# Early-fusion transformer on one core: routing in fewer, wider steps, and the projection bank read first

### Which function is being tuned?

```python
h = concatenate([tokens(x), txt], axis=1)                   # 16 x 165 x 256
h = h + L0_attn(layernorm(h))                               # causal, 16 heads of 16
h = h + L0_ffn(layernorm(h))                                # rank 64, gelu
h = h + L1_attn(layernorm(h))                               # not causal
h = h + L1_ffn(layernorm(h))

# in L1_attn
per_step = (xa @ rh_w + rh_b)[..., 0]
radius = clip(per_step / 100.0, 0.5, 2.0)                   # scales cos and sin of q and k
qn, kn = ln(rotary(q)), ln(rotary(k))                       # normalised for each head
attn = softmax(qn @ kn^T / 4)

# L1_ffn
router_logits = einsum('bsd,de->bse', x, gate_w)
top_logits, top_idx = top_k(router_logits, 2)
top_w = softmax(top_logits)
y = the sum over both choices of top_w * (silu(x @ w1[e]) @ w2[e])
```

### What was edited?

In the second attention, radius and gate columns are read out of `ps_m` before the two rotation products read `ps_qk`. In both attentions, in a slot with two input tiles, VectorE reads out the first one's projection right after the second maxima of the quarter; before, this stood behind the head sums, the low half, the copies and three head steps. TensorE does the value matmuls of group 0 before the transpose of the second input tile and not behind it. In routing, the running sum over the experts' block counts is one multiplication by a loaded triangle and one reduction in place of a memset and eight dependent additions; slot, block and lane numbers of both choices are worked out together; the lane marks of the second choice are written in three parts, each with its own signal to TensorE; and the last steps are interleaved. The triangle is one more load among the late ones, with its count raised from 28 to 29 in the waits on them.

```diff
@@ -167,6 +167,7 @@
         valid = sb("valid", [128, NT])
         block_no = sb("block_no", [128, NBK])
         lane_no = sb("lane_no", [128, BK])
+        below = sb("below", [128, (NE + 1) * NE])
         choice_1 = sb("choice_1", [128, 2, NT])
         spare_1 = sb("spare_1", [128, NBK])
 
...
@@ -784,9 +785,9 @@
                     doubled(t)
 
                 def projected(t):
-                    rotated(t)
                     if not causal:
                         radius(t)
+                    rotated(t)
 
                 def slot(s, i):
                     ins, outs, mids, done = in_tiles(s), out_tiles(s), mid_tiles(s), tiles_upto(s - 1)
@@ -811,6 +812,8 @@
                             split(outs[0])
                         if has(s + 1):
                             maxes(s + 1, 1)
+                        if two_in and not alone(s):
+                            projected(ins[0])
                         if not causal:
                             for t in late(s - 1):
                                 sums(t)
@@ -825,7 +828,7 @@
                         if two_out or not outs:
                             head_step(s, 1)
                         head_step(s, 2)
-                        if two_in or alone(s):
+                        if alone(s):
                             for t in ins[0:1]:
                                 projected(t)
                         head_step(s, 3)
@@ -1157,10 +1160,10 @@
                         if two_out or alone(s):
                             for t in outs[0:1]:
                                 k_turned(t)
+                        if has(s):
+                            weighted(s, 0)
                         if two_in and not alone(s):
                             x_turned(ins[1])
-                        if has(s):
-                            weighted(s, 0)
                     elif i == 2:
                         if has(s):
                             scores_T(s, 2)
@@ -1368,7 +1371,9 @@
                 xr = sb("xhat_r", [128, NT, D], to=e)
                 lg = sb("lg", [128, NT, NE], to=e)
                 val = sb("val", [128, NT, NE], to=e)
-                hot = [sb(f"hot{i}", [128, NT, NE], to=e) for i in range(2)]
+                hots = sb("hots", [128, 2, NT, NE], to=e)
+                hot = [hots[:, i, :, :] for i in range(2)]
+                below_b = sb("below_b", [128, NE + 1, NE], to=e)
                 taken = sb("taken", [128, NT + 1, NE], BF16, to=e)
                 best = [sb(f"best{i}", [128, NT], to=e) for i in range(2)]
                 idx = sb("idx", [128, NT], to=e)
@@ -1379,8 +1384,8 @@
                 before = sb("before", [1, NBK, NE], to=e)
                 expert_f = sb("expert_f", [1, NBK], to=e)
                 weight = [sb(f"weight{i}", [128, NT], to=e) for i in range(2)]
-                slot_i = sb("slot_i", [128, NT], I32, to=e)
-                part_i = sb("part_i", [128, NT], I32, to=e)
+                slot_i, part_i, rest_i = [sb(n, [128, 2, NT], I32, to=e) for n in ("slot_i", "part_i", "rest_i")]
+                place, part, rest = [sb(n, [128, 2, NT], to=e) for n in ("place", "part", "rest")]
                 in_block = sb("in_block", [128, NT, NBK], to=e)
 
                 in_lane = [xT[:, i, :].rearrange("p (t l) -> p t l", l=BK) for i in range(2)]
@@ -1389,6 +1394,7 @@
                 xhat_ready, diff_done, exp_done = sem("xhat_ready_r", e), sem("diff_done", e), sem("exp_done_r", e)
                 taken_set, taken_ready, ranks_done = sem("taken_set", e), sem("taken_ready", e), sem("ranks_done", e)
                 marks_ready, lanes_done, rows_written = sem("marks_ready", e), sem("lanes_done", e), sem("rows_written", e)
+                LANE_PARTS = (((0, NT),), ((0, 7), (7, 14), (14, NT)))
                 lanes = ps_m[:, 0:2 * NBK].rearrange("p (w j) -> p w j", w=2)
                 ranks = ps_qk[:, 0:(NT + 1) * NE].rearrange("p (t x) -> p t x", x=NE)
                 with nc.Block() as block:
@@ -1434,10 +1440,9 @@
                         link(nc.vector.tensor_scalar(n_i[:, :], ranks[:, NT, :], float(BK - 1), None, ALU.add))
                         link(nc.vector.tensor_scalar(n_i[:, :], n_i[:, :], BK.bit_length() - 1, None, ALU.logical_shift_right))
                         link(nc.vector.tensor_copy(blocks[:, :], n_i[:, :]))
-                        link(nc.vector.memset(first_block[:, 0:1], 0.0))
-                        for x in range(NE):
-                            link(nc.vector.tensor_tensor(first_block[:, x + 1:x + 2], first_block[:, x:x + 1], blocks[:, x:x + 1], ALU.add))
-
+                        link(nc.vector.tensor_tensor(below_b[:, :, :], below[:, :].rearrange("p (x y) -> p x y", y=NE),
+                                                     blocks[:, :].unsqueeze(1).to_broadcast([128, NE + 1, NE]), ALU.mult))
+                        link(nc.vector.tensor_reduce(first_block[:, :], below_b[:, :, :], AX.X, ALU.add))
                         link(nc.vector.scalar_tensor_tensor(out=val[:, :, :], in0=first_block[:, 0:NE].unsqueeze(1).to_broadcast(full), scalar=float(BK),
                                                             in1=ranks[:, 0:NT, :], op0=ALU.mult, op1=ALU.add))
 
@@ -1445,21 +1450,22 @@
                         marked = [128, NT, NBK]
 
                         def on_blocks(x):
-                            return x[:, :].unsqueeze(2).to_broadcast(marked)
-
+                            return x.unsqueeze(2).to_broadcast(marked)
+
+                        link(nc.vector.tensor_tensor(hots[:, :, :, :], hots[:, :, :, :], val[:, :, :].unsqueeze(1).to_broadcast([128, 2, NT, NE]), ALU.mult))
+                        link(nc.vector.tensor_reduce(place[:, :, :], hots[:, :, :, :], AX.X, ALU.add))
+                        link(nc.vector.tensor_copy(slot_i[:, :, :], place[:, :, :]))
+                        link.count(nc.vector.tensor_scalar(part_i[:, :, :], slot_i[:, :, :], BK.bit_length() - 1, None, ALU.logical_shift_right))
+                        link(nc.vector.tensor_scalar(rest_i[:, :, :], slot_i[:, :, :], BK - 1, None, ALU.bitwise_and))
+                        link.count(nc.vector.tensor_copy(part[:, :, :], part_i[:, :, :]))
+                        link(nc.vector.tensor_copy(rest[:, :, :], rest_i[:, :, :]))
                         for i in range(2):
-                            link(nc.vector.tensor_tensor(hot[i][:, :, :], hot[i][:, :, :], val[:, :, :], ALU.mult))
-                            link(nc.vector.tensor_reduce(idx[:, :], hot[i][:, :, :], AX.X, ALU.add))
-                            link(nc.vector.tensor_copy(slot_i[:, :], idx[:, :]))
-                            link(nc.vector.tensor_scalar(part_i[:, :], slot_i[:, :], BK.bit_length() - 1, None, ALU.logical_shift_right))
-                            link(nc.vector.tensor_copy(idx[:, :], part_i[:, :]))
-                            link(nc.vector.tensor_tensor(in_block[:, :, :], on_blocks(idx), block_no[:, :].unsqueeze(1).to_broadcast(marked), ALU.is_equal))
+                            link(nc.vector.tensor_tensor(in_block[:, :, :], on_blocks(part[:, i, :]), block_no[:, :].unsqueeze(1).to_broadcast(marked), ALU.is_equal))
                             nc.vector.tensor_tensor(marks[i][:, :, 0, :], in_block[:, :, :], on_blocks(choice_1[:, i, :]), ALU.mult)
-                            nc.vector.tensor_tensor(marks[i][:, :, 1, :], in_block[:, :, :], on_blocks(weight[i]), ALU.mult)
-                            link(nc.vector.tensor_scalar(part_i[:, :], slot_i[:, :], BK - 1, None, ALU.bitwise_and))
-                            link(nc.vector.tensor_copy(idx[:, :], part_i[:, :]))
-                            nc.vector.tensor_tensor(in_lane[i][:, :, :], idx[:, :].unsqueeze(2).to_broadcast([128, NT, BK]),
-                                                    lane_no[:, :].unsqueeze(1).to_broadcast([128, NT, BK]), ALU.is_equal).then_inc(marks_ready, 1)
+                            link(nc.vector.tensor_tensor(marks[i][:, :, 1, :], in_block[:, :, :], on_blocks(weight[i][:, :]), ALU.mult))
+                            for lo, hi in LANE_PARTS[i]:
+                                nc.vector.tensor_tensor(in_lane[i][:, lo:hi, :], rest[:, i, lo:hi].unsqueeze(2).to_broadcast([128, hi - lo, BK]),
+                                                        lane_no[:, :].unsqueeze(1).to_broadcast([128, hi - lo, BK]), ALU.is_equal).then_inc(marks_ready, 1)
 
                         link(nc.vector.tensor_tensor(before[:, :, :], first_block[0:1, 1:NE + 1].unsqueeze(1).to_broadcast([1, NBK, NE]),
                                                      block_no[0:1, :].unsqueeze(2).to_broadcast([1, NBK, NE]), ALU.is_le))
@@ -1468,12 +1474,12 @@
                         link(nc.vector.tensor_copy(block_expert[:, :], expert_f[:, :]))
 
                         dve.wait_ge(lanes_done, 1)
+                        link.count(nc.vector.tensor_scalar(lane_row[:, :], lanes[:, 0, :], 1.0, -1.0, ALU.max, ALU.add))
```

(13 more changed lines are left out.)

### What did one profiled run look like?

How to read it: one execution, slowest core, us unless ns; L and a number is a source line. 1 busy time by engine, 2 the same in 40 slices (tenths; PEclk the granted TensorE clock), 3 DMA queues, 4 the chain that set the end, 5 groups by cost and what they waited for, 6 DMA issues and landing times. The chain is left out here.

```text
span 1095.3 us, 26530 instructions
## 1 busy us (share of the span) xinstructions
PE 926.9 (85%) x10691; PEld 605.5 (55%) x10692; DVE 668.0 (61%) x1652; ACT 388.0 (35%) x664; POOL 223.6 (20%) x233
## 2 busy tenths in 40 slices
PE   6378999999978997787989898989973799999990
PEld 4145666666653333365666565666653566666660
DVE  2467677676774678789687678686649122222225
ACT  1044455555422333343444344444313222222210
POOL 1012400100000012231121131221000344444430
PEclk9689999999997997899999899999995899999995
DMA  8120000000000000000000000000009111111218
GB/s 285 58 84 2 3 2 4 2 3 3 2 3 0 1 1 1 1 2 1 2 2 2 1 2 1 2 2 2 2 18 388 40 62 63 62 63 62 67 49 301
DMA packets 26817, 45.20 MB, mean 41 GB/s; under 512 B 6387, under 2 KB 16840, under 8 KB 26712
## 3 DMA queue, kind: packets, MB, share of 16 engines
q1 hardware_dynamic: 14268, 21.84, 5.8%
q0 software_dynamic: 4704, 12.85, 3.7%
q10 hardware_dynamic: 7740, 8.99, 2.4%
HBM read 31.23 MB, written 11.83 MB: 39 GB/s over the span
## 5 line engine op out<-in xcount | busy, mean ns | idle before, releaser
L700 DVE TENSOR_REDUCE nm<-s_ps 128x4 bf16<-128x220 f32 (+1 forms) x160 | 132.1, 842 | 77.8 <-PE s_ps L1067 77.7
L924 ACT ACTIVATE prob<-st_ps 128x660 f32<-128x660 f32 (+1 forms) x128 | 110.1, 860 | 192.8 <-PE st_ps L1098 192.8
L625 POOL TENSOR_TENSOR ru<-ru,rw 128x512 f32<-128x512 f32 x42 | 53.7, 1279 | 366.3 <-DVE rw L671 366.3
L1115 PE MATMUL ps_y<-prob,vblk 128*32 128x165 f32 (+2 forms) x1536 | 100.3, 290 | 2.0 <-DVE xT L708 1.1
L1115 PE MATMUL ps_y<-prob,ones_v 128*32 128x165 f32 (+2 forms) x1536 | 97.2, 284 | 0.0
L1006 PE MATMUL ps_qk<-w_qk,xT 128*128 128x512 f32 x168 | 88.8, 653 | 2.4 <-DVE rw L671 2.0
L704 DVE RECIPROCAL rec<-ps_y 128x165 f32<-128x165 f32 x64 | 75.9, 1186 | 14.8 <-PE ps_y L1115 14.8
L1115 PEld LDWEIGHTS ps_y<-prob,ones_v 128*32 128x32 f32 x1536 | 66.2, 111 | 11.0
L1115 PEld LDWEIGHTS ps_y<-prob,vblk 128*32 128x32 f32 x1536 | 56.3, 110 | 26.8 <-issue 8.3
L1572 POOL DMA_INDIRECT x_in<-x_rows,lane_row x49 | 47.8, 976 | 109.8 <-POOLq L1394 90.9
L1098 PE MATMUL st_ps<-nmT,sel 128*128 128x165 bf16 (+2 forms) x768 | 68.9, 226 | 0.0
(11 more groups left out here) (261 smaller groups left out, 1754.1 us busy)
## 6 DMA issues: line engine op xcount, KB each, us to landing
w<-in_w SPq DMA_DIRECT2D x16, 512.0 KB, 10.6
hx<-in_txt SPq DMA_DIRECT2D x1, 2688.0 KB, 15.6
yr<-y_rows SPq DMA_DIRECT2D x3, 768.0 KB, 9.9
yr<-y_rows ACTq DMA_DIRECT2D x3, 768.0 KB, 10.7
x_rows<-xhat_r ACTq DMA_DIRECT2D x2, 896.0 KB, 12.4
wide<-in_patches SPq DMA_DIRECT2D x3, 592.0 KB, 6.1
out<-yr SPq DMA_DIRECT2D x3, 384.0 KB, 7.9
out<-yr ACTq DMA_DIRECT2D x3, 384.0 KB, 6.6
```

Source lines behind the costliest of these rows:

```text
L625: nc.gpsimd.tensor_tensor(ru[t % NRU][:], ru[t % NRU][:], rw[t % 2][:], ALU.add).then_inc(roped, 1)
L700: nc.vector.tensor_reduce(y, x, AX.X, ALU.max, negate=True).then_inc(max_done, 1)
L924: nc.scalar.activation(prob[g % 2][:, :, 0:WE], st_ps[:, :, 0:WE], ACT.Exp, scale=HD ** -0.5).then_inc(exp_done, 1)
L1115: mm = nc.tensor.matmul(ps_y[r:r + 32, T * i + q0:T * i + q1], vblk[b % 2][:, c, u, :] if i == 0 else ones_v[:, :], prob[g % 2][:, j, o:o ...
```

### How long did it take before?

| | us |
|---|---|
| median of 3 runs | 1096.41 |
| lowest and highest | 1095.9, 1099.11 |
| profiled execution | 1097.11 |
| its span | 1095.3 |
| TensorE busy in the span | 926.9 |
| VectorE busy in the span | 668.0 |
| 465 to 765 us (second attention): TensorE, VectorE busy | 266.64, 239.00 |
| 676 to 702 us (one slot with two input tiles): TensorE, VectorE busy | 21.06, 18.81 |
| 819 to 857 us (routing): TensorE, VectorE busy | 14.50, 29.79 |

### Faster or slower?

Faster: a run takes 1.5% less time than it did.

| | before | after |
|---|---|---|
| median us | 1097.44 (4 runs) | 1081.16 (4 runs) |
| lowest and highest | 1095.9, 1099.11 | 1077.7, 1083.53 |
| profiled execution | 1097.11 | 1083.53 |
| its span | 1095.3 | 1081.7 |
| TensorE, VectorE busy in the span | 926.9, 668.0 | 926.1, 669.7 |

The ratio of after to before is 0.9849, with a 95% interval of 0.9815 to 0.9883.

The account below looks back on a forecast made before the run. TensorE was taken to bound the second attention, busy 266.6 of 300 us. Of 20.7 us there about 15 stay; 15 - 1 + 1.6 = 15.6 us, rounded down a little, gave 1082 us, range 1075 to 1090.

Parts of the forecast that it names:

- Nearly all of the 15.9 us to go: Second attention: TensorE's wait before transposing the second input tile, 15.9 us in 4 waits, would almost all go.
- About 1.6 us of slow clock at each of three waits: Second attention: value matmuls slowed behind three long waits would regain about 1.6 us each, 4.8 us in all.
- 1.5 to 2 us given back in each slot, about 15 us stay: Second attention: VectorE's passed-over work still falls in each of three long slots, cutting 20.7 us to about 15.
- Radius ahead of rotation, 1 us lost: Second attention: VectorE waits some 0.5 us more in each tile, mostly in idle time; 1 us lost.
- The first attention: nothing: First attention: the wait for the projection bank hardly exists there, so no gain was expected.
- Routing, 1.6 us: Routing: first lanes ready 0.9 us earlier, 0.5 us saved between choices, TensorE then the limit; with shorter tail about 1.6.
- The rival, later keys in each of 17 slots: Attention slots: keys 0.5 us later in each, saved wait only moves to next scores; 1103 us, slower given 0.03.

### Why was the prediction right in the whole, and where its terms missed?

The kernel went from 1097.44 to 1081.16 us; 1082 was predicted, with a range of 1075 to 1090. The main cause is the one named: in the second attention TensorE could not transpose the second input tile of a slot before VectorE had read radius and gate columns out of the shared bank `ps_m`, and VectorE, which takes its list in order, had put that read behind head sums, the low half and head steps. TensorE's wait for it fell from 15.9 us in 4 waits to none from 470 to 765 us. The three slots with a long wait (those of batches 2, 6 and 9) went from 89.11 to 71.17 us, which is 17.94 us: 12.1 us of TensorE's idle time and 5.8 us in which it had been busy longer with the same matmuls at a lower clock. All other slots of that attention from the one of batch 1 on took 22.04 + 223.73 us before and 22.04 + 223.70 after. With the early read as the only new order, beside the new routing, the kernel took 1083.65 us and the three slots 73.79. The Trainium skill (PSUM — Partial Sum Buffer, Engine vs sequencer instructions) states that VectorE's queue is strict FIFO and that TensorE's matmuls start in program order; by that rule a finished bank waits for whatever was listed ahead of its reader, and the trace agrees: the bank was complete near 680.7 us and was read at 685.2.

Point by point:

- **"Nearly all of the 15.9 us to go": right.** Early read alone, with the other two orders as before, took 15.3 us off the three slots and left waits of 5.0 us. The swap alone (value matmuls ahead of the transpose) took off 3.6 us. Swap and radius first together, without the early read, took off 12.2 us, so radius first was worth 8.5 us on top of the swap. Radius first alone was not run; of the two orders that were, the early read is by far the larger. With the early read in place, radius first brings the sum to 17.9 us and the swap to 18.6, and having both adds nothing. The three orders overlap; their gains must not be added.
- **"About 1.6 us of slow clock at each of three waits": right in kind, a little small.** With the same matmuls TensorE was busy for 24.46, 24.28 and 24.31 us in the three slots before, and for 22.03, 22.41 and 22.80 after, so the clock gave 5.8 us where 4.8 was put down. The granted clock there was 0.89, 0.88 and 0.94 before and 1.00 after. The kernel with the swap alone shows the clock's part once more: against the one with all three orders as before, TensorE was idle 5.4 us less in the three slots but busy 1.8 us more, so that only 3.6 us came of it. Behind a remaining wait of 3.07 us two groups of value matmuls took 1.86 us each, where 1.04 and 1.01 are usual. The Trainium skill (TensorE: Matmul & The Clock Gate, What's actually happening) describes a gate on the engine's clock that is set by how busy it has recently been, at two rates; these durations agree with it.
- **"1.5 to 2 us given back in each slot, about 15 us stay": missed, too cautious by 2.9 us.** Of the 20.7 us taken as the whole, 5.7 were held back. In the three slots the long waits were 15.3 us, and new waits took 3.18 of it (scores for maxima 2.14, the turned maxima 1.04 more than before): 15.3 - 3.2 + 5.8 = 17.9 us. Against the forecast the giving back was 2.5 us smaller and the clock gave 1.0 more, while 0.6 of the 15.9 us, nearly all of it one short wait, stood outside these slots, where no length changed. VectorE's passed-over work found room, for VectorE itself had been idle in these slots: the maxima at 690.71 us before had waited 4.08 us for scores that TensorE had been kept from.
- **"Radius ahead of rotation, 1 us lost": about right beside the other two orders, wrong without them.** With rotation first again and the other two orders kept, the three slots were 70.46 us and not 71.17, so 0.7 us, and slot 0 was 2.1 us shorter (18.02 against 20.13) with a granted clock of 1.00 from 462 to 490 us. Slot 0 also took 18.03 us with the early read alone and 20.20 with early read and radius first, so the difference stands in two pairs of kernels; each was profiled once, and whether the order sets it is open. The kernel with rotation first took 1075.85 us, 5.3 us less than the change; how much of this belongs to the order is open too, as the next point shows. Where one of the other two orders is missing, radius first is a gain in the three slots: 2.6 us with the early read alone beside it (73.79 to 71.17), 8.5 us with the swap alone beside it (85.48 to 76.94). The forecast had it only as a cost.
- **"The first attention: nothing": right as far as the runs tell, though the profiled execution seemed to say otherwise.** Up to the end of the first attention it lost 6.8 us. But the kernel with only the rotation put first again has the same order of instructions there and took 236.70 us between the first and the last marker of that attention, against 242.55 for the change and 236.30 before; with all orders as before it was 239.36. The difference is in the granted clock (0.85 against 1.00 from 76 to 119 us), and what set that is open. What the change does cost is 0.46 us in the slots after the first two, 198.98 against 198.52, and only the kernels that keep TensorE's swap show it.
- **Routing, 1.6 us: 1.35 us to the end of its lists, and of that little arrives.** From the first operation of routing to VectorE's last it was 36.13 us before and 34.78 after, to the start of that operation. That TensorE would be the limit was right: it began its lane matmuls 0.9 us earlier and ran all 84 in one stretch of 12.93 us. The wait of 0.53 us between the choices went, but the stretch from first to last lane matmul became only 0.2 us shorter (13.14 to 12.93), so the end came 1.08 us earlier and not 1.4. From the start of routing to the last expert output it was 249.06 us before and 248.89 after. With routing changed and nothing else the kernel took 1095.87 us, a ratio of 0.999 with an interval of 0.9962 to 1.0018, in which no gain can be told. Twelve operations fewer on VectorE were worth almost nothing, since the lane matmuls behind them, at a granted clock of 0.62 from 805 to 841 us, set the end.
- **The rival, later keys in each of 17 slots: did not come.** The waits for keys (L1021 before, L1024 now) stayed at 5.1 and 5.3 us from 470 to 765 us, and the slots without a long wait kept their length. Its other half, that the saved wait only moves to the next scores, held for 2.1 of the 15.3 us in the three slots.

### What carries over to other kernels?

When one engine waits for a bank that has been complete for microseconds, look at what the reader does meanwhile: move the read up in its list before making any of its operations faster, and count the slow clock behind the wait as part of its price. Several reorderings against one wait overlap, so try each alone; here one carried 15.3 of 17.9 us, and another, radius first, was worth 8.5 us beside the swap, 2.6 beside the early read, and cost 0.7 beside both. And compare stretches with the same instructions in several executions before a loss in one of them is laid to the change.

### What did the runs show of the hardware?

Executions of the same order of instructions differ by the granted clock early on: the first two slots of the first attention took 37.71 us in the kernel with rotation first again and 43.57 us in the changed one. Over whole runs the kernel before lay between 1089.21 and 1103.9 us in 13 runs on one chip, so differences of 2 or 3 us between these kernels say little without the slots behind them.

VectorE and GpSimd held each other up. After the change, from 470 us on, the low half (L678) took 0.68 us in the 9 of its 18 runs in which GpSimd stood still, and 1.54 or 1.55 in the 9 that began within 0.1 us of GpSimd's L630. An operation of 32 columns (L750) took 0.17 us with GpSimd idle and 1.19 where it ended with GpSimd's L626, which took 1.72 us itself where 1.27 is usual:

```profile
675.75 1.07 POOL L630 TENSOR_TENSOR ru<-ru,head_s 128x512 f32<-128x512 f32 x1 [7.35 <-DVE head_s L743]
675.82 1.55 DVE L678 TENSOR_TENSOR hl<-ru,hl 128x512 f16<-128x512 f32 x1
...
676.78 1.72 POOL L626 TENSOR_TENSOR ru<-ru,rw 128x512 f32<-128x512 f32 x1
...
677.35 1.19 DVE L750 SCALAR_TENSOR_TENSOR head_s<-head_s,hz 128x32 f32<-128x32 f32 x1
```

The Trainium skill (SBUF — State Buffer, SBUF: two separate sides) states that the two share a pair of ports as an exclusive lock for a whole instruction, among others where a VectorE operation with two SBUF inputs meets a GpSimd operation that reads SBUF, as here. The rows agree: the delayed operations end 0.55 and 0.04 us behind the other engine's (677.37 behind 676.82, 678.54 behind 678.50), as if each had waited for the whole of it. This is not new with the change: before, in the same slot, the low half also took 1.55 us, and VectorE's L755, beside GpSimd's rotation sum (L625, at 685.33), took 1.24 us instead of 0.16. About 1.9 us of VectorE go this way in such a slot in either kernel.
